# Adding the causal triangle by an accumulating matmul in the row-maximum pass

### What does this kernel compute?

```python
x = x + attn(layernorm(x), Wqkv, Wo)
x = x + ffn(layernorm(x), W_base, b_base, W_gate, A, B)

# attn
scores = jnp.einsum('bqhd,bkd->bhqk', q, k) * scale
alibi = slopes[:, None, None] * (pos_k - pos_q).astype(jnp.float32)
causal = pos_k <= pos_q
scores = jnp.where(causal[None, None], scores + alibi[None], NEG_INF)
probs = jax.nn.softmax(scores, axis=-1)
attn = jnp.einsum('bhqk,bkd->bqhd', probs, v).reshape(B, S, H)
return attn @ Wo
# ffn
delta = jnp.einsum('bner,eor->bno', (x @ A_e) * route_w, B)
return x @ W_base.T + b_base + delta * SCALING
```

### Which lines change?

The triangle (0, or -1e30 where the key lies after the query) is copied as bfloat16 into `cmask` once, with a bfloat16 identity. In each diagonal slot a matmul of the identity with `cmask`, repeated for the heads of the bank, accumulates onto the last 128 keys of each head. VectorE then takes one plain negated maximum per slot where it ran, for each head, an add-and-minimum instruction that wrote the sum back and gave the negated maximum by an accumulator read.

```diff
--- before.py
+++ after.py
@@ -42,6 +42,7 @@
 QT = CH // P
 NCH = B * S // CH
 UH = 4
+MASKED = (0, 1, 2, 3)
 PAIRS = H // UH // 2
 NB = 2 * PAIRS
 NK = B * NB
@@ -216,6 +217,8 @@
         bias_sb = sb("bias_sb", [P, D])
         ident = sb("ident", [P, P])
         future = sb("future", [P, CH])
+        identb = sb("identb", [P, P], BF16)
+        cmask = sb("cmask", [P, P], BF16)
         kmask = sb("kmask", [P, 3])
         iota = sb("iota", [P, E])
         kv = k_tmp[0:112, 0:CH]
@@ -253,6 +256,7 @@
         c_in = sem("c_in")
         w2_in = sem("w2_in")
         ones_set = sem("ones_set")
+        mask_set = sem("mask_set")
 
         x0_in = [sem(f"x0_in{t}") for t in range(QT)]
         x_in = [sem("x_in0"), sem("x_in1")]
@@ -556,11 +560,16 @@
                 b = k // NB
                 width = P * (t + 1) if kind == "diag" else CH
                 k0 = CH * late if kind == "diag" else 0
+                masked = kind == "diag" and t in MASKED
                 for a, j in enumerate(js):
                     col = unit_col(2 * k + late, j, i) + t * P
                     last = nc.tensor.matmul(bank[:, a * width:(a + 1) * width], q_op[0:ROW_MAX, bass.ds(col, P)],
                                             k_op[0:ROW_MAX, b, k0:k0 + width],
-                                            start=True, stop=True)
+                                            start=(a == 0 or not masked), stop=not masked)
+                if masked:
+
+                    last = nc.tensor.matmul(bank[:, 0:len(js) * width].rearrange("p (a k) -> p a k", k=width)[:, :, width - P:width],
+                                            identb[:], cmask[:, None, :].broadcast_to((P, len(js), P)), start=False, stop=True)
                 last.then_inc(slot_full, 1)
 
             def scores(m, at, i):
@@ -682,6 +691,7 @@
                 if c == 2:
 
                     pe.wait_ge(c_in, 16 * N_C)
+                    pe.wait_ge(mask_set, 2)
                     pe.wait_ge(k_ready, 1)
                     pe.wait_ge(q_loaded, 16 * 6)
                 for m in range(5):
@@ -958,7 +968,7 @@
                     dve.wait_ge(slot_full, at_loop(idx + 1, i, 2 * NSL))
                     width = P * (t + 1) if kind == "diag" else CH
                     where = 1 if kind == "full" else 0
-                    if kind == "diag":
+                    if kind == "diag" and t not in MASKED:
 
                         if i is not None:
                             dve.nop(nofuse=True)
@@ -982,6 +992,9 @@
                 normalised(c, range(QT))
             dve.wait_ge(w_in, 16 * N_W)
             dve.wait_ge(c_in, 16 * N_C)
+            dve.wait_ge(ident_in_sem, 16)
+            nc.vector.tensor_copy(identb[:], ident[:]).then_inc(mask_set, 1)
+            nc.vector.tensor_copy(cmask[:], future[:, CH - P:CH]).then_inc(mask_set, 1)
             among = early_slots()
             for c in range(NCH):
                 for m in range(5):
```

### What does the profiler show before the change?

One profiled execution on the slowest core, in us unless ns is written; L12 is line 12 of the kernel. 1 busy time (PEld: TensorE's weight loads), 2 busy tenths in 40 slices (PEclk: granted clock), 3 DMA queues, 4 the chain that ended last, 5 costly groups with the idle time before them and its releaser, 6 DMA issues.

```text
span 788.3 us, 16078 instructions
## 1 busy us (share of the span) xinstructions
PE 691.0 (88%) x4224; PEld 299.5 (38%) x4224; DVE 576.1 (73%) x1851; ACT 356.9 (45%) x493; POOL 187.6 (24%) x340
## 2 busy tenths in 40 slices
PE   4486535989999999999999999999999996699997
PEld 2243212333344344344334334334433453355553
DVE  6175344989988988989898998898892372366664
ACT  2133010246676666676666666666666410011111
POOL 0010101132242242133233224224233311222221
PEclk9888677999999999999999999999999999699999
DMA  9559799111043052062061085500000189400001
GB/s 235 71 150 128 113 129 224 67 37 64 31 59 55 29 70 43 27 74 52 16 96 39 16 108 91 84 30 16 15 29 30 37 141 162 117 27 27 27 27 53
DMA packets 37592, 56.06 MB, mean 71 GB/s; under 512 B 6028, under 2 KB 19468, under 8 KB 37524
## 3 DMA queue, kind: packets, MB, share of 16 engines
q1 hardware_dynamic: 35468, 49.17, 35.1%
q0 software_dynamic: 1792, 6.29, 2.4%
q10 hardware_dynamic: 288, 0.07, 0.0%
HBM read 35.72 MB, written 19.79 MB: 70 GB/s over the span
## 4 chain that ended last, share of the span: by engine, by line
PE 67%; DMA 14%; DVE 11%; issue 4%; SPq 3%; ACT 1%; DVEq 0%; POOL 0%; POOLq 0%; ACTq 0%
PE psum L606 19%; PE psum L561 16%; PE psum L588 9%; PE psum L630 5%; PE psum L652 5%; DMA q_dram<-work 4%; PE psum L585 4%; DMA arena<-q_dram 4%; DMA x_sb<-in_x 4%; DVE psum L967 3%; PE psum L522 3%; DMA out<-wqkv_sb 3%; DVE negm L972 2%; PE psum L647 1%; PE psum L662 1%
## 5 line engine op out<-in xcount | busy, mean ns | idle before, releaser
L791 ACT ACTIVATE work<-psum 128x1024 f32<-128x1024 f32 (+1 forms) x320 | 289.7, 943 | 161.6 <-PE psum L588 136.2
L967 DVE CUSTOM_DVE_ANT_0 psum<-psum,future 128x384 f32<-128x384 f32 (+3 forms) x512 | 240.0, 517 | 33.1 <-PE psum L561 26.2
L561 PE MATMUL psum<-k_op,arena 106*128 106x512 bf16 (+3 forms) x768 | 209.5, 331 | 35.6 <-DMA arena<-q_dram 20.2
L972 DVE TENSOR_REDUCE negm<-psum 128x1 f32<-128x512 f32 x256 | 163.1, 684 | 29.1 <-PE psum L561 28.4
L606 PE MATMUL psum<-work,v_op 128*32 128x512 f32 (+3 forms) x1536 | 164.3, 500 | 0.4 <-POOL work L1152 0.4
L588 PE MATMUL psum<-arena,k_op 109*128 (+4 forms) x640 | 158.6, 316 | 1.0 <-ACT work L791 0.8
L1152 POOL TENSOR_SCALAR_AFFINE_SELECT work<-work 128x512 f32<-128x512 f32 x128 | 81.6, 637 | 276.5 <-ACT work L791 276.5
L561 PEld LDWEIGHTS psum<-k_op,arena 106*128 (+1 forms) x768 | 69.9, 97 | 192.7 <-issue 95.7
L522 PE MATMUL psum<-work,wqkv_sb 128*128 128x512 f32 (+1 forms) x160 | 83.1, 642 | 15.9 <-issue 15.2
L585 PE MATMUL psum<-arena,k_op 116*128 (+1 forms) x512 | 85.1, 221 | 0.0
L588 PEld LDWEIGHTS psum<-arena,k_op 109*128 109x128 bf16 x640 | 60.3, 98 | 35.7 <-ACT work L791 8.9
(11 more groups left out here) (84 smaller groups left out, 453.1 us busy)
## 6 DMA issues: line engine op xcount, KB each, us to landing
o_dram<-o_sb SPq DMA_DIRECT2D x32, 256.0 KB
q_dram<-work POOLq DMA_DIRECT2D x16, 384.0 KB, 3.1
arena<-q_dram SPq DMA_DIRECT2D x12, 512.0 KB, 17.8
arena<-q_dram SPq DMA_DIRECT2D x48, 128.0 KB, 5.9
arena<-o_dram SPq DMA_DIRECT2D x32, 128.0 KB, 8.9
arena<-rcp_dram SPq DMA_DIRECT2D x32, 128.0 KB, 9.4
out<-wqkv_sb SPq DMA_DIRECT2D x16, 256.0 KB, 2.0
x_sb<-in_x SPq DMA_DIRECT2D x3, 1024.0 KB, 9.0
```

Source lines behind the costliest of these rows:

```text
L561: last = nc.tensor.matmul(bank[:, a * width:(a + 1) * width], q_op[0:ROW_MAX, bass.ds(col, P)], k_op[0:ROW_MAX, b, k0:k0 + width], start=T ...
L791: nc.scalar.activation(probs[:, n % 4, heads * hp:heads * (hp + 1), 0:w], src, ACT.Exp).then_inc(exp_done, 1)
L967: last = nc.vector.tensor_tensor_reduce(keys, keys, future[:, CH - width:CH], -1.0, 3e38, ALU.add, ALU.min, negm[:, late, 0, j * QT + t:j ...
L972: nc.vector.tensor_reduce(dst, psum[:, idx % NSB, 0:len(js) * width].rearrange("p (a k) -> p a k", a=len(js)), AX_X, ALU.max, negate=True) ...
```

### How fast was the old version?

| | us, unless said otherwise |
|---|---|
| median of 3 runs (788.66 to 791.53) | 790.23 |
| span of the profiled execution | 788.3 |
| TensorE busy | 691.0 (88%) |
| VectorE busy | 576.1 (73%) |
| ScalarE busy | 356.9 (45%) |
| GpSimd busy | 187.6 (24%) |
| 330 to 460 us: TensorE, VectorE, ScalarE busy | 126.9, 118.2, 85.3 of 130 |
| 200 to 590 us: value product matmuls (L606), of 1536 in all | 1296 |
| chain that ended last: TensorE, DMA, VectorE | 67%, 14%, 11% |

### Did it help?

Slower: a run takes 0.98% more time than it did.

| | before | after |
|---|---|---|
| median, us | 789.85 | 797.43 (795.71 to 798.5) |
| ratio of the times | | 1.0098 (95% interval 1.0078 to 1.0118) |
| span of the profiled execution | 788.3 | 795.9 |
| TensorE busy | 691.0 | 708.9 |
| VectorE busy | 576.1 | 548.6 |

The change costs 7.6 us, 1.0%, where 2 us less were forecast; the time lies inside the range of 775 to 802 us, on the other side of 790. The first copy of transposed maxima begins at 130.2 us in both traces, the last one 6.5 us later after the change. The 14 steps that end with that last copy went from 401.8 to 409.7 us, 0.56 us lost in each. The two opening steps before them (step 0 lies among the projections) went from 63.1 to 61.8 us. Part of these 1.3 us may be TensorE's granted clock, 0.97 there before and 1.00 after, so they are not shown to come from the change. In the 14 steps the clock was 1.00 in both.

The account below looks back on a forecast made before the run. The prediction took TensorE to carry the chain from 200 to 590 us, with VectorE also close to its limit. 790 - 29 (VectorE relieved) + 27 (mask matmuls) = 788 us, range 775 to 802.

Parts of the forecast that it names:

- step 0: The step spread among the projections: put at 0, less VectorE work against more TensorE work.
- the VectorE cut: Pairs replaced by plain maxima: 2.6 us a step off VectorE, 0.5 left for bursts, -29 us over 15 steps.
- 2.4 us a step on the path: 200 to 590 us: VectorE's maximum instructions hold 8.3% of TensorE's chain, 32 us, when all three banks are full.
- the pair over 384 keys: VectorE's add-and-minimum with accumulator read at 384 keys: 0.60 us, read by starts.
- The mask's price: 24 accumulating matmuls a step on TensorE, all on the path: 1.8 us a step, +27 us over 15 steps.
- the single pieces: Accumulating mask matmuls on TensorE, of 128 or 256 columns: 0.057 us for each 128 columns.
- The rival that was named: Banks fill later with only three there, VectorE's waits mostly stay: half of 2.4 us left, 799 us; slower 0.37.
- two engines at their limit: 200 to 590 us: TensorE carries the chain, VectorE is busy 90%; both close to their limit.

### Why was the prediction wrong?

The prediction was 788 us: 29 us won by plain maxima, 27 us lost to the mask matmuls. The kernel took 797.4 us, 7.6 us more than before.

**The main cause.** The change takes work from VectorE and gives work to TensorE in all 24 diagonal slots of a step, but in 12 of them TensorE's work alone sets the pace. A step (28.7 us before) has two stretches, marked by VectorE's copies of the transposed maxima. The early, short stretch, about 10 us, holds the 12 diagonal slots of the early half of the queries and 3 full slots (512 keys without a triangle, untouched by the change). The late, long stretch, about 18.5 us, holds the 12 diagonal slots of the late half and the other 13 full slots. With only the 12 early diagonal slots changed the kernel took 796.0 us against 788.9 before, +7.1 us; with only the 12 late ones changed it took 790.6 us, +1.7; the whole change costs 7.6. The mean early stretch is 10.23 us before, 10.14 with plain maxima and no mask, and 10.69 with both: the plain maxima are worth 0.1 us there and the mask costs about 0.5. In the late stretch plain maxima alone give 0.60 us and the mask then takes 0.70, so the two nearly cancel (18.47 to 18.57 us).

**The step that failed: what the VectorE cut is worth.** The prediction took 2.6 us a step off VectorE and supposed that this clears 1.9 of its 2.4 us a step on the path, 29 us in 15 steps. With the plain maxima alone and no mask matmul the kernel took 777.5 us, 11.9 us less than before; with the mask matmul there they were worth 9.6 us (807.0 against 797.4). In the last 14 steps of the 16 (the two opening ones are told apart) this is 0.7 and 0.6 us a step, where 1.9 had been put. Three things were wrong there.

First, the share on the path was too large. With the maxima cut to half of their keys and no mask the kernel took 763.8 us and VectorE's maxima were nearly off the chain (at most 0.1% of 200 to 590 us), so all that they could give was 25.6 us and not 36 (15 times 2.4). In the profiled executions (788.3 and 759.4 us) the 14 steps gave 1.3 us each (401.8 to 383.3 us); the two opening steps became 8.2 us shorter, though step 0 had been put at nothing (some of the 8.2 us may be the granted clock, 0.97 there before and 1.00 in this run).

Second, an average over the step hid where the cut falls. Half of it falls in the early stretch, where VectorE wasn't awaited. The trace of the kernel before shows this: of the maxima's pieces on its chain, 31.3 us lie in 14 late stretches and 1.1 us in 14 early ones.

Third, and least, the cut was somewhat smaller. With plain maxima alone VectorE's busy time over the 14 steps fell from 362.7 to 336.1 us, 1.9 us a step and not 2.6. Part of that is the pair over 384 keys, put at 0.60 us: where VectorE had slots waiting, four of them took 2.21 us, 0.55 each (before; start us, us, instruction):

```profile
384.64 0.57 DVE L967 CUSTOM_DVE_ANT_0 psum<-psum,future 128x384 f32<-128x384 f32 x1
...
386.33 0.60 DVE L967 CUSTOM_DVE_ANT_0 psum<-psum,future 128x384 f32<-128x384 f32 x1
386.85 0.14 DVE L967 DVE_READ_ACCUMULATOR2_ANT negm<- 128x1 f32 x1
386.85 2.77 DVE L972 TENSOR_REDUCE negm<-psum 128x1 f32<-128x512 f32 x4
```

**The mask's price was too high too.** It had been put at 1.8 us a step, 27 us, all on the path. Measured by leaving the matmul out, it is 23.4 us where VectorE's maxima are cut to half of their keys (787.2 against 763.8), 19.9 with plain maxima (797.4 against 777.5), and 17.6 us when it is added to the kernel before (807.0 against 789.4), that is, where VectorE is most loaded. The chain of waits after the change shows the single pieces as forecast (start us, us, what):

```profile
407.25 0.11 PE psum L571
...
415.29 0.06 PE psum L571
```

128 columns take 0.06 us and 256 take 0.11. The Trainium skill, in "TensorE: Matmul & The Clock Gate", section "Wait — 56ns, not 53.3ns?", has back-to-back matmuls at 128 columns start 55.6 ns apart at 2.4 GHz. The trace agrees with its 0.06 us; the granted clock was 1.00 from 200 to 590 us in both traces, the 2.4 GHz level. With half maxima the mask lengthens the late stretch by 0.92 us (17.26 to 18.18), as its 16 times 128 columns should (16 times 0.057 is 0.91), but the early one by only 0.52 (10.13 to 10.65). Why 0.4 us of it costs nothing there is not shown.

**Both errors together.** In the 14 steps the forecast was -1.9 and +1.8 us a step; measured are -0.7 for the plain maxima alone and +1.25 for the mask on top of them, together +0.56. Two terms that were both too large nearly cancelled in the forecast, so its number came within 10 us though neither term was right.

**The rival that was named.** "Half of the 2.4 us of waits stays, 799 us" came near the time. About half of what the maxima hold did stay: 13.7 of 25.6 us without the mask (777.5 against 763.8), 10.2 with it. But 799 also rests on a gain of 18 us and a price of 27, where 12 and 20 were measured, so its number is in part luck. Its reason, that a bank fills later with only three banks there, isn't what the runs show: with the mask's later filling less stays than without it, and with the mask in place and short maxima the same three banks cost nothing (0.0% of the chain, 787.2 us). The 10.2 us go when the maxima get shorter: 5.4 in 14 late stretches (18.57 to 18.18 us each), 0.6 in the early ones, and 4.5 in the two opening steps.

**Why busy shares misled.** Before, TensorE was busy 97% and VectorE 90% from 200 to 590 us, and the prediction read this as two engines at their limit throughout. TensorE's work limits in the early part of each step, and both wait on each other in the late part. The Trainium skill, in "Perfetto Trace Analysis", section "Identifying the Most-Contended Engine", warns that matmul busy time isn't a good measure of closeness to the roofline. The runs agree: before, TensorE's busy time left 9.9 us of the 14 steps open (391.9 of 401.8 busy), yet with half-wide maxima and no mask these steps were 18.5 us shorter.

### What carries over to other kernels?

Before work is moved from one engine to another inside a repeated step, cut the step at instructions that mark its parts (here the two copies of the transposed maxima), and read for each part which engine the chain waits for: the saving counts only where the relieved engine is awaited, and the cost counts wherever the loaded engine sets the pace. Where the parts differ, the same edit can be priced in each alone; here one half cost 7.1 us and the other 1.7. The share of an engine on the chain is not the gain of a cut of the same size: here VectorE's maxima had 2.4 us a step on it, relieving them wholly gave 1.3, and plain maxima cut their work by 1.9 and gave 0.7.

### What was not expected of the hardware?

Weight loads of score matmuls on TensorE waited for VectorE in sum for 43.6 us (plus 2.9 for the matmuls) from 200 to 590 us after the change, and for 41.0 us in the run with half maxima, where VectorE's maxima hold 0.0% of the chain. The matmuls themselves waited 0.5 us in that run. So the sums of the weight loads hardly follow what is lost. From that run (list of waits: engine, line, waited for, us in total, times, longest us):

```profile
DVE negm L982 <- PE psum L571: 99.5, 185, 0.9
DVE negm L982 <- PE psum L566: 41.7, 123, 0.8
PEld psum L566 <- DVE negm L982: 41.0, 52, 0.8
...
PE psum L566 <- DVE negm L982: 0.5, 1, 0.5
```

One maximum instruction of two heads of 256 keys takes 687 ns and one of 512 keys of one head 685 ns: the split over two outputs cost nothing that shows.
